# A recurrence of 512 steps: the state in three chunks instead of two, side sums in a new order

## What was changed

Blocks go in three chunks (3, 3 and 2) instead of two (3 and 5). TensorE's order within a stage has nine groups of matmuls instead of four; a few early products (block 2 into chunk 1, blocks 1 and 2 into chunk 2) come later than the others of their blocks. The rests lie in two buffers that the stages use by turns. The forecast's part for the product is written in one instruction instead of one a chunk. The side sums stand at other places, some with a semaphore of their own in place of a shared one.

```diff
-CHUNKS = [(0, 3), (3, 8)]
+CHUNKS = [(0, 3), (3, 6), (6, 8)]
-ORDER = [(0, 0), (0, 1), (1, 0), (1, 1)]
+ORDER = [((0, 3), 0), ((0, 2), 1), ((0, 1), 2),
+         ((3, 6), 0), ((3, 4), 1),
+         ((6, 8), 0), ((2, 3), 1), ((4, 8), 1), ((1, 8), 2)]
...
-        tanh_parts = sb("tanh_parts", [P, NC, ROWS], F16)
+        tanh_parts = sb("tanh_parts", [P, 2, NC, ROWS], F16)
...
+        def rest_part(stage, j):
+
+            return tanh_parts[:, stage % 2, CHUNKS[j][0]:CHUNKS[j][1], B * REST:B * (REST + 1)]
...
-                for j in range(NCH):
-                    nc.scalar.activation(tanh_part(j, FIRST), by_block(tanh_hat, CHUNKS[j]), ACT.Copy,
-                                         scale=TANH_SCALE).then_inc(parts_ready[j], 1)
+                nc.scalar.activation(first_part((0, NC)), all_blocks(tanh_hat), ACT.Copy,
+                                     scale=TANH_SCALE).then_inc(first_ready, STAGES)
...
-                    for place, (kj, j) in enumerate(ORDER):
-                        if not seen[kj]:
-                            pe.wait_ge(parts_ready[kj], counted)
-                            seen[kj] = True
+                        pe.wait_ge(first_ready, counted)
+                    for place, (ks, j) in enumerate(ORDER):
+                        if seen < NCH and ks[1] > CHUNKS[seen][0]:
+                            pe.wait_ge(parts_ready[seen], counted)
+                            seen += 1
```

More of the change, by code:

```diff
@@ L270, in build @@
         forecast_ready = sem("forecast_ready")
+        first_ready = sem("first_ready")
         hat_ready = sem("hat_ready")
@@ L274, in build @@
         q_share_ready = sem("q_share_ready")
-        z_ready = sem("z_ready")
         q_part_ready = sem("q_part_ready")
         side_ready = sem("side_ready")
-        drive_ready = sem("drive_ready")
+        q_sum_ready = sem("q_sum_ready")
+        p_sum_ready = sem("p_sum_ready")
+        p_all_ready = sem("p_all_ready")
+        p_raw_ready = sem("p_raw_ready")
+        drive_p_ready = sem("drive_p_ready")
+        g0_ready = sem("g0_ready")
         traced = sem("traced")
@@ L481, in _ @@
             nc.scalar.activation(first_now[:, :], tanh_sb[:, :], ACT.Copy, scale=TANH_SCALE).then_inc(start_ready, 1)
-            for j in range(NCH):
-                nc.scalar.activation(tanh_part(j, FIRST), by_block(tanh_sb, CHUNKS[j]), ACT.Copy,
-                                     scale=TANH_SCALE).then_inc(start_ready, 1)
+            nc.scalar.activation(first_part((0, NC)), all_blocks(tanh_sb), ACT.Copy,
+                                 scale=TANH_SCALE).then_inc(start_ready, 1)
             nc.scalar.activation(square[:, :], q_st[0][:, :], ACT.Square, scale=unit_of[1.0]).then_inc(square_ready, 1)
@@ L509, in _ @@
                     if following == FORECAST_PASS:
-                        first_part_for_rest(act.snap(made + step))
+                        first_part_for_rest(made)
                     now = made
@@ L636, in _, with products @@
                 output(B - 1, t)
-            def products(s, kj, j, begins, ends, parts):
+            def products(s, weights, ks, j, begins, ends, parts):
                 n0, n1 = CHUNKS[j]
-                for k in range(*CHUNKS[kj]):
+                for k in range(*ks):
                     for half in range(2):
@@ L646, in products @@
                                 product(s, j)[SQ * g:SQ * g + B * (parts.stop - parts.start), :],
-                                tanh_parts[:, k, B * parts.start:B * parts.stop],
+                                tanh_parts[:, weights, k, B * parts.start:B * parts.stop],
                                 coup[:, k, half, g, n0:n1, :].rearrange("p c i -> p (c i)"),
-                                start=begins and k == CHUNKS[kj][0] and half == 0,
-                                stop=ends and k == CHUNKS[kj][1] - 1 and half == 1,
+                                start=begins and k == ks[0] and half == 0,
@@ L651, in products, with blocks_left @@
+                                stop=ends and k == ks[1] - 1 and half == 1,
                                 tile_position=(0, SQ * g), skip_group_check=True)
                 return last
-            pe.wait_ge(start_ready, NCH + 2)
-            for kj, j in ORDER:
-                last = products(1, kj, j, kj == 0, kj == NCH - 1, slice(FIRST, FIRST + 1))
+            def blocks_left(place, j):
+                return sum(ks[1] - ks[0] for ks, to in ORDER[place:] if to == j)
+            pe.wait_ge(start_ready, 3)
@@ L658, in _ @@
+            for place, (ks, j) in enumerate(ORDER):
+                last = products(1, FORECAST_PASS % 2, ks, j, blocks_left(place, j) == NC,
+                                blocks_left(place + 1, j) == 0, slice(FIRST, FIRST + 1))
             last.then_inc(start_done, 1)
-            with pe.Fori(1, 1 + (STAGES + 1) * STEPS, STAGES + 1) as counted:
+            with pe.Fori(1, 1 + STAGES * STEPS, STAGES) as counted:
                 for s in range(STAGES):
-                    seen = [False] * NCH
-                    left = [NCH] * NCH
+                    seen = 0
@@ L665, in _ @@
                     if s == FORECAST_PASS:
-                        counted = pe.snap(counted + 1)
-                    for place, (kj, j) in enumerate(ORDER):
-                        if not seen[kj]:
-                            pe.wait_ge(parts_ready[kj], counted)
-                            seen[kj] = True
-                        left[j] -= 1
-                        last = products(s, kj, j, left[j] == NCH - 1, left[j] == 0,
+                        pe.wait_ge(first_ready, counted)
+                    for place, (ks, j) in enumerate(ORDER):
+                        if seen < NCH and ks[1] > CHUNKS[seen][0]:
+                            pe.wait_ge(parts_ready[seen], counted)
+                            seen += 1
+                        last = products(s, s % 2, ks, j, blocks_left(place, j) == NC,
+                                        blocks_left(place + 1, j) == 0,
@@ L859, in q_of, with rest_of @@
                      by_block(base, CHUNKS[j])).then_inc(q_next[j], 1)
-            def rest_of(j, made):
+            def rest_of(stage, j, made):
                 dve.wait_ge(tanh_ready[j], made)
-                axpy(tanh_part(j, REST), by_block(tanh_sb, CHUNKS[j]), TANH_SCALE,
+                axpy(rest_part(stage, j), by_block(tanh_sb, CHUNKS[j]), TANH_SCALE,
                      by_block(first_now, CHUNKS[j]), ALU.subtract).then_inc(parts_ready[j], 1)
@@ L888, in drive_with_first, with drive_with_last_first, z_of_clipped @@
                 return V.tensor_tensor(all_blocks(drive_first), all_blocks(drive_p), first_sums(rows), ALU.add)
+            def drive_with_last_first(now):
+                dve.wait_ge(drive_p_ready, now)
+                drive_with_first()
             def z_of_first():
-                return axpy(z[:, :], drive_first[:, :], DT / 2, q_st[0][:, :]).then_inc(z_ready, 1)
+                axpy(z[:, :], drive_first[:, :], DT / 2, q_st[0][:, :])
+            def z_of_clipped(now):
+                dve.wait_ge(side_ready, now)
+                z_of_first()
             def z_of_second():
-                axpy(z2[:, :], g0[:, :], -DT / 2 * RISE, z[:, :]).then_inc(z_ready, 1)
+                axpy(z2[:, :], g0[:, :], -DT / 2 * RISE, z[:, :])
             def y_of():
-                axpy(y[:, :], drive_first[:, :], DT / Y_PART, q_st[0][:, :]).then_inc(side_ready, 1)
+                axpy(y[:, :], drive_first[:, :], DT / Y_PART, q_st[0][:, :])
             def y_less_g0():
@@ L907, in z_of_third, with q_sum_r1, q_sum_r2 @@
                 dve.wait_ge(q_part_ready, now)
-                axpy(z3[:, :], y_less[:, :], Y_PART, q_part[:, :]).then_inc(z_ready, 1)
+                axpy(z3[:, :], y_less[:, :], Y_PART, q_part[:, :])
             def q_sum_g0():
[L912 to L920, removed]
+                axpy(q_sum[0][:, :], g0[:, :], Q_SUM[0] / (DT / 2), drive_p[:, :]).then_inc(q_sum_ready, STAGES)
+            def q_sum_r1(now):
+                dve.wait_ge(q_sum_ready, now)
+                axpy(q_sum[1][:, :], q_sum[0][:, :], DT / 2 / Q_SUM[1], q_st[1][:, :])
+            def q_sum_r2(made):
+                dve.wait_ge(q_next[NCH - 1], made)
                 axpy(q_sum[2][:, :], q_st[2][:, :], Q_STEP[1], q_sum[1][:, :])
@@ L933, in g0_of, with p_sum_g0, p_sum_q2 @@
             def g0_of():
-                axpy(g0[:, :], p_st[:, :], -BETA, q_st[0][:, :])
-            def p_sum_g0():
+                axpy(g0[:, :], p_st[:, :], -BETA, q_st[0][:, :]).then_inc(g0_ready, STAGES)
+            def p_sum_g0(now):
+                dve.wait_ge(g0_ready, now)
                 axpy(p_sum[0][:, :], g0[:, :], P_SUM[0] / P_ALL, q_st[0][:, :], ALU.subtract)
             def p_sum_r1():
-                axpy(p_sum[1][:, :], q_st[1][:, :], P_SUM[1] / P_ALL, p_sum[0][:, :])
-            def p_sum_q2():
```

(92 more changed lines are left out.)

20 lines of the change are left out of this document (7 added, 13 removed).

## The program it belongs to

```python
def _derivative(q, p, drive, coupling, bias):
    i_couple = jnp.tanh(q) @ coupling.T          # 8 x 1024 times 1024 x 1024
    dq = q - q ** 3 / 3.0 - p + drive + i_couple + bias
    dp = EPSILON * (q + ALPHA - BETA * p)
    return (dq, dp)
...
def scan_fn(carry, drive):
    q, p = carry
    q, p = _rk4_step(q, p, drive, coupling, bias)   # four derivatives, then q and p are clipped
    return ((q, p), q)
(_, _), q_trace_tbn = jax.lax.scan(scan_fn, (q0, p0), drive_tbn)
...
x = x + _L0_cond_ref(...)     # attention
x = x + _L1_cond_ref(cond_2048, cond_2048, x, coupling, bias)
```

## Where the time went without the edit

| what | value |
|---|---|
| time, median of 3 runs | 5475.62 us (5475.42 to 5476.76) |
| profiled execution | 5474.95 us, span 5473.1 us |
| TensorE matmul busy | 4355.4 us, 80% of the span |
| TensorE weight load busy | 3675.5 us, 67% |
| VectorE busy | 4921.8 us, 90% |
| ScalarE busy | 2036.0 us, 37% |
| chain that ended last | VectorE 43%, TensorE 42%, issue 13%, ScalarE 1% |

### One profiled run, no edit

The page is one execution under the profiler, slowest core; times in us unless marked ns, Lnnn a source line. Parts: engine busy times, 40 slices in busy tenths (PEclk is TensorE's granted clock), DMA queues, the critical chain, the costliest instruction groups (busy, mean ns, idle before and its releaser), DMA issues.

```text
span 5473.1 us, 576379 instructions
## 1 busy us (share of the span) xinstructions
PE 4355.4 (80%) x263627; PEld 3675.5 (67%) x263627; DVE 4921.8 (90%) x28491; ACT 2036.0 (37%) x9479; POOL 5.7 (0%) x16
## 2 busy tenths in 40 slices
PE   8987777777777777777777777777777777777777
PEld 3446666666666666666666666666666666666666
DVE  6779999999999999999999999999999999999998
ACT  4433333333333333333333333333333333333333
POOL 0000000000000000000000000000000000000000
PEclk9999999999999999999999999999999999999999
DMA  5100000000000000000000000000000000000000
GB/s 228 49 17 0 0 8 0 8 0 8 0 0 8 0 8 0 8 0 0 8 0 8 0 8 0 0 8 0 8 0 8 0 0 8 0 8 0 8 0 8
DMA packets 11599, 57.09 MB, mean 10 GB/s; under 512 B 2616, under 2 KB 2616, under 8 KB 8512
## 3 DMA queue, kind: packets, MB, share of 16 engines
q1 hardware_dynamic: 11056, 55.84, 2.6%
q10 hardware_dynamic: 528, 1.05, 0.1%
HBM read 40.11 MB, written 16.78 MB: 10 GB/s over the span
## 4 chain that ended last, share of the span: by engine, by line
DVE 43%; PE 42%; issue 13%; ACT 1%; DVEq 0%; DMA 0%; SPq 0%; ACTq 0%
PE ps L645 37%; DVE xb L690 18%; DVE tanh_parts L690 6%; DVE xb L851 6%; DVE xb L871 2%; DVE drive L690 2%; DVE xb L888 2%; DVE xb L970 2%; DVE xb L959 2%; PE ps L533 2%; DVE xb L966 1%; ACT xb L452 1%; PE ps L551 1%; PE ps L587 1%; PE ps L576 1%
## 5 line engine op out<-in xcount | busy, mean ns | idle before, releaser
L645 PE MATMUL ps<-coup,tanh_parts 128*8 128x96 f16 (+1 forms) x262272 | 4024.0, 219 | 1076.5 <-DVE tanh_parts L690 1068.1
L645 PEld LDWEIGHTS ps<-coup,tanh_parts 128*8 128x8 f16 x262272 | 3514.7, 87 | 1586.5 <-DVE tanh_parts L690 1499.4
L690 DVE SCALAR_TENSOR_TENSOR xb<-xb 128x64 f32<-128x64 f32 (+2 forms) x14851 | 2558.1, 209 | 35.1
L452 ACT ACTIVATE xb<-xb 128x24 f32<-128x24 f32 (+1 forms) x4098 | 940.2, 229 | 2945.6 <-DVE xb L690 2935.0
L851 DVE STREAM_TRANSPOSE xb<-ps 128x96 f32<-128x96 f32 (+1 forms) x4096 | 1291.9, 315 | 298.3 <-PE ps L645 264.2
L690 DVE SCALAR_TENSOR_TENSOR tanh_parts<-xb,first_now 128x24 f16<-128x24 f32 (+1 forms) x4098 | 702.0, 171 | 53.9
L497 ACT ACTIVATE xb<-xb 128x64 f32<-128x64 f32 x2048 | 499.1, 244 | 64.3
L871 DVE SCALAR_TENSOR_TENSOR xb<-xb 128x64 f32<-128x64 f32 x2049 | 454.1, 222 | 40.9 <-issue 40.9
L465 ACT ACTIVATE tanh_parts<-xb 128x24 f16<-128x24 f32 (+1 forms) x1024 | 178.4, 221 | 16.1
L458 ACT ACTIVATE xb<-xb 128x64 f32<-128x64 f32 x512 | 131.3, 256 | 131.5 <-DVE xb L690 131.5
L959 DVE TENSOR_SCALAR xb<-xb 128x64 f32<-128x64 f32 x512 | 158.1, 309 | 0.0
(11 more groups left out here) (69 smaller groups left out, 677.7 us busy)
## 6 DMA issues: line engine op xcount, KB each, us to landing
xb<-in_x SPq DMA_DIRECT2D x8, 2048.0 KB, 7.8
drive<-in_x_pt SPq DMA_DIRECT2D x8, 2048.0 KB, 24.3
out_pt<-drive SPq DMA_DIRECT2D x16, 1024.0 KB, 4.7
drive<-in_coupling_t SPq DMA_DIRECT2D x8, 512.0 KB, 11.2
mask_v<-in_cond SPq DMA_DIRECT2D x8, 132.0 KB
probs<-in_wo ACTq DMA_DIRECT2D x1, 1024.0 KB, 5.4
w_qkv<-in_wq SPq DMA_DIRECT2D x1, 64.0 KB, 3.8
w_qkv<-in_wk SPq DMA_DIRECT2D x1, 64.0 KB, 5.2
```

Source lines behind the costliest of these rows:

```text
L452: nc.scalar.activation(cols(tanh_sb, CHUNKS[j]), cols(q, CHUNKS[j]), ACT.Tanh, scale=unit_of[1.0])\
L645: last = nc.tensor.matmul(product(s, j)[SQ * g:SQ * g + B * (parts.stop - parts.start), :], tanh_parts[:, k, B * parts.start:B * parts.sto ...
L690: return V.scalar_tensor_tensor(out=out, in0=a, scalar=factor, in1=c, op0=ALU.mult, op1=op1)
```

## Forecast, written ahead of the run

The prediction took a VectorE-TensorE ring with VectorE nearly full as the bound: 0.24 us a stage added, offset by filled waits and a product 0.12 us earlier, 9.85 instead of 9.94 us a step, 45 us off: 5430 us, range 5290 to 5560.

## On the chip

Run time went up by 2.8%.

The changed kernel takes 5626.95 us (median of 4 runs, 5626.34 to 5627.38) against 5475.52 us of the kernel before: a ratio of 1.0276 with a 95% interval of 1.0258 to 1.0294. It is 151 us slower.

What follows compares the result with a forecast made beforehand.

Steps and rivals of the forecast that it cites:

- The sum: Time loop: VectorE's added work against its idle time, plus gains, laid out as 9.85 us a step instead of 9.94, 45 us off.
- laid out at 9.85 us on the average: A step of four stages: about 2.34 us for stage 1 and 2.45 to 2.52 us for the others, against 9.94 before.
- What bounds the kernel before: Time loop stages, about 2.48 us: VectorE and TensorE form one ring of transpose, new state, tanh, rest, next product; VectorE has little air.
- its only air: VectorE's idle time: 0.13 us a stage ahead of its 96-column transposes and some 0.08 us elsewhere; extra work uses it up.
- the 0.08 us a stage: VectorE's idle time in a stage that lies elsewhere than ahead of the 96-column transposes, some 0.08 us.
- the rest stands behind the transpose: In a stage, the rest at 3004.62 waits behind the 160-column transpose that began at 3004.35; afterwards it waits behind a shorter one.
- TensorE has 0.52 us of slack, so 64 more matmuls shouldn't bind: TensorE in each stage: its 0.52 us of slack takes the 64 extra matmuls, so they should not bind.
- The 0.24 us a stage for VectorE's extra instructions: VectorE, each stage: split transpose 0.10 us, extra update and rest 0.07 each; as much as all idle time.
- the new dealing: VectorE's order in a stage: waits inside the old order, for tanh or its own results, can be filled; no separate size.
- The gain of 0.12 us from the first product's earlier end: TensorE, each stage: first chunk's product ends after 8,960 instead of 9,984 of 16,384 columns, 0.12 us earlier.
- The strongest way to slower: Time loop: VectorE becomes the bound with its old waits kept, 0.04 us more a stage, 5560 us; slower overall had chance 0.33.

## Looking back

### Why the prediction was wrong

The kernel was forecast at 5430 us, in a range of 5290 to 5560 us; it took 5627 us, 151 us more than the 5475.5 us before.

**The main cause** is that the turn of VectorE's loop, hidden before, lies on the path after the change. A step is four stages, one for each evaluation of the derivative, and one turn of the loop makes two steps. The changed kernel takes 10.40 us for the step with a turn and 10.02 us for the one without, the plain step; before, every step took 9.94 us, turn or not. Of the 0.38 us, 0.29 lie in the stage in which the loop turns and 0.09 in the last stage of the same step, where TensorE waits that much longer inside its run for the last rest; what holds that rest back was not traced. 256 turns of 0.38 us are 97 of the 151 us. Four steps a turn instead of two, and nothing else, brought 5627 down to 5578 us, 49 us for 128 turns, and the turns left in that kernel still show (10.38 us against 9.96 to 10.11). What lets the turn show is that the changed order leaves VectorE too little slack around it: with four of VectorE's side sums left out the step with the turn fell from 10.40 to 10.17 us, and the plain step stayed at 10.00. Added instructions alone do not bring it into view: in the kernel before, with only VectorE's transpose, update and rest of the large chunk made in two pieces each, all steps took 10.73 to 10.76 us, turn or not. The sum had no term for the turn, though the profile before showed VectorE idle for 0.16 us there with no engine to wait for.

**The second part** is that the plain step is no shorter than before. It was laid out at 9.85 us on the average and took 10.02, 0.085 more than before, 43 of the 151 us. In two of the four stages the first rest still stands behind a transpose that waits for TensorE's last product. With the rest put ahead of that transpose in both, the plain step took 9.93 us and the kernel 5581 us, 46 us less. The gain came in one of the two (2.30 instead of 2.51 us); the other gained 0.03 us, and the remaining two became 0.15 us longer together. What holds these three at 2.53 to 2.55 us was not traced.

**The remaining 11 us** lie at the start of the time loop. When the third product of the second step begins, the changed kernel is 14 us behind already (408.05 against 393.58 us), after waits of TensorE of up to 2.54 us that the profile puts down to no engine; their cause stays open. The 97 and 43 us are some 3 us too high together by rounding: over the whole loop a pair of steps is 0.54 us longer.

**What bounds the kernel before** was the step that failed first. The prediction took VectorE, with 90% busy, as nearly full and counted its idle time as its only air. (Of the 0.08 us a stage that it put elsewhere than ahead of the 96-column transposes, the row it named shows 0.02.) Leaving four of VectorE's side sums out of every step of the kernel before, 0.67 us a step by the distances of starts, moved nothing: 5475.63 against 5475.69 us. The ring before is another: TensorE's whole run (1.96 us), the 160-column transpose that waits for its end, the first chunk's rest that stands behind that transpose, and the next run, 2.48 us. The prediction had seen that the rest stands behind the transpose, and not that the transpose starts 0.05 us after TensorE's end. The Trainium skill, "Perfetto Trace Analysis", section "Identifying the Most-Contended Engine", takes the engine with the highest occupancy as the one to work on first, and judges TensorE by its weight loads' busy share, 67% here, among others; by that rule it was VectorE, and the runs here do not agree: its work was in the shadow of the ring.

**"TensorE has 0.52 us of slack, so 64 more matmuls shouldn't bind"** was wrong. TensorE idles, but it is in the ring for its whole run. In the kernel before, the 160-column matmuls cut into 96 and 64 columns cost 174 us: the run took 2.01 instead of 1.96 us, and the period 2.57 instead of 2.48 us. The Trainium skill, "TensorE: Matmul & The Clock Gate", section "Wait — 56ns, not 53.3ns?", has some 2.5 ns fixed for every matmul at the full clock; for 64 more in four strips side by side that is an estimate of 16 times 2.5, 40 ns, near the 50 ns measured. After the change TensorE is still in the ring: with about a third of its matmuls and columns left out the plain step fell from 10.02 to 9.66 us.

**The 0.24 us a stage for VectorE's extra instructions** came near a measured cost by luck. Made alone in the kernel before, they cost 414 us, 0.20 us a stage, but not by filling VectorE: TensorE's run lasted 2.10 us instead of 1.96, as its later matmuls waited for a later second rest, and the transposes ahead of the first rest took 0.33 us instead of 0.27. Nor did VectorE's instructions set the changed kernel's plain step: four side sums left out of it, 340 us by the distances of starts, gained 62 us, nearly all at the turn. It was right that the new dealing, the new places of the side sums, takes most of the loss back: three chunks at the old places took 5849 us, with the new places 5627. But the dealing has no worth of its own: with two chunks it took 5922 us.

**The gain of 0.12 us from the first product's earlier end**, which the new order of the matmuls was to bring, did not come on the average. From the start of TensorE's run to the first transpose the four stages of a plain step take 1.34, 1.22, 1.36 and 1.47 us, and 1.32 to 1.39 us before. TensorE starts early and then waits inside its run for the later rests: the changed kernel's runs last 2.05 to 2.20 us, where the same 192 matmuls without such waits, in the old order, lasted 2.01.

**The strongest way to slower** named VectorE as the new bound with its old waits, 0.04 us more a stage, and 5560 us. The direction came true, the size and the mechanism did not: 151 us over 2048 stages are 0.074 us a stage, and what was traced of them sits at the turn and at a rest behind a transpose, not in an even excess of VectorE's work.

### What to carry to other kernels

Before a change in a ring of engines, add up one round of it link by link until the sum is the period; here 1.96 + 0.05 + 0.27 + 0.14 + 0.06 = 2.48 us was all there to be read, and an engine that is busy for 90% of the time can stand outside it, as VectorE did here, and one that is idle for 20% in it, as TensorE. Where slack is spent on purpose, ask what else lived in it: gaps with no releaser, as a loop's turn, cost nothing here until the slack was gone, and the cheap test is to unroll once more. The order of the side work was made for one grain of chunks, and neither half of such a change could be judged alone: both together cost 151 us, three chunks with the old places of the side sums 374, and the new places with two chunks 446.

### What the runs showed of the hardware

A turn of VectorE's loop keeps two instructions 0.50 us apart in the changed kernel (3009.09 to 3009.59), where a rest is otherwise followed after 0.10 us: 0.40 us. In the kernel before the same turn keeps them 0.38 us apart, where a 64-column instruction is otherwise followed after 0.14 us: 0.24 us. The Trainium skill, "Advanced Engine Details and Errata", section "Control Flow Timing", has 51 ns for a branch and 108 ns for a compare-and-branch; both turns measured here are longer than the two together, and the trace decides.

With TensorE's work in the changed kernel cut from 192 to 128 matmuls a stage, the run behind the loop's turn, after 1.13 to 1.15 us of idle TensorE, took 2.52 us at 141 of the 253 turns read in the trace. The granted clock of such a run (at 2241.13) is 0.50, the lower level of 1.2 GHz; at the other 112 turns, after the same idle time, it took 1.50 us, at 1.00 or 2.4 GHz (the run at 2221.35). The step with the turn took 10.78 us with a lowered run and 10.11 without. And 20 runs elsewhere in the step took 2.52 us after 0.82 or 0.83 us of idle time (the run at 2203.44, at 0.50), which hundreds of others had ahead of them at the full clock. So the idle time right ahead of a run does not by itself tell its clock here. Less work on TensorE can be paid back in clock.
